# Router logits folded into the value and output projections of a gated attention block with a mixture of experts

## The edit

1. The router's matrix `w_red @ wg_n.T` is centred over its 256 rows. Its 8 columns stand behind the 256 columns of the value weights (`wkv_s`), and, multiplied by the gated `Wout`, behind those of `wout`. The value projection of a token block gives `x_n @ Wr` in 8 extra columns, scaled back by the first layer norm's deviation (`sig`) and kept in `lx`. The output projection gives the other share. Their sum with the bias share `bo`, times the second reciprocal deviation, is the logits.
2. The tail drops the normalised rows, their 8 transposes, the copies and the logits' own matmuls. It gains one small add per piece, a bias add and a multiplication on VectorE, and most of its VectorE steps run earlier.
3. The value projection of the 4 token blocks goes one block to a PSUM bank of 264 columns, with one more small eviction each. The two bank-pairs of context blocks stay.
4. `Late` computes the centred matrix, the gated `Wout` times it and the bias share, in steps of the first two batches of `project`.
5. Six small loads and the second batch's load are issued behind the first barrier, and one memset of the set-up moves from GpSimd to ScalarE.

```diff
-        psV = [... nc.psum_tensor(f"psV{p}", [P, 2, D], F32) for p in range(2)]
+        psV = [... nc.psum_tensor(f"psV{p}", [P, 2 * D], F32) for p in range(2)]
+        BLOCKS = ((0, 1), (2, 3), (4,), (5,), (6,), (7,))
 def first_loads(sp):
-            late.load(sp, *tail_weights)
-            load(sp, 1, 1)
 ...            # project, sync engine, after the barrier
+                late.load(sp, *tail_weights)
+                load(sp, 1, 1)
                 for b in range(B):
 ...            # project, gpsimd, rstd
+                    wait(pool, v_out, VN * (b - 1))
+                    pool.tensor_tensor(sig[p][:], ve[:], rs[:], ALU.mult).then_inc(sig_done, 1)
 ...            # project, scalar
-                    for t in range(4):
+                    act.wait_ge(sig_done, b + 1)
+                    for t, blocks in enumerate(BLOCKS):
+                        for n, block in enumerate(blocks):
                             ins = act.activation(vs[p][:, :, block, :, 0:DH], ...)
+                            if block >= NB:
+                                ins = act.activation(c["lx"][...], psV[t % 2][:, D:WX], ACT.Copy,
+                                                     scale=sig[p][:, block - NB:block - NB + 1])
 ...            # project, tensor
+                        if t == 2 and isinstance(b, int) and b == 0:
+                            pe.wait_ge(late.router_ready, 1)
+                                w = wkv_s[:, kc, D:2 * D + E] if block >= NB else wkv_s[:, kc, D:2 * D]
 def tail_vector(...):
-        dve.tensor_tensor(row[:, n:n + m, 0:D], p.bank(n)[:, 0:m * D]..., tl.xres[:, n:n + m, :], ALU.add)
+        dve.tensor_tensor(row[:, n:n + m, 0:D], of[:, :, 0:D], tl.xres[:, n:n + m, :], ALU.add)
+        dve.tensor_tensor(lg[:, n:n + m, :], of[:, :, D:WX], share, ALU.add).then_inc(p.read(j), 1)
+    def bias():
+        k.add(dve.tensor_tensor(lg[:], lg[:], c["bo"][:].unsqueeze(1).to_broadcast([P, NB, E]), ALU.add))
     def logits():
+        k.add(dve.tensor_tensor(lg[:], lg[:], bc(tl.rs[:]), ALU.mult))
         k.add(dve.tensor_reduce(lmax[:], lg[:], AX.X, ALU.max))
 def tail_tensor(...):
-                ins = pe.matmul(ps[:, m * D:(m + 1) * D], ..., c["wout"][:, k, :], ...)
-    elif j in T_PIECES:
-            ins = pe.transpose(ps[:, n * P:(n + 1) * P], tl.xres[:, n, k * P:(k + 1) * P], c["ident"][:])
-    elif j == LOGITS:
-                ins = pe.matmul(ps[:, n * E:(n + 1) * E], tl.hT[:, k, n * P:(n + 1) * P], c["wrg"][:, k, :], ...)
+                ins = pe.matmul(ps[:, m * 512:m * 512 + WX], ..., c["wout"][:, k, :], ...)
-def tail_copy(...): ...
-def normal(...): ...
 def attend(...):
-        TAIL_ROW = {(1, 10): 0, (1, 12): 1, (1, 14): 2, (3, 2): RANKS}
-        TAIL_COL = {(2, 9): T_PIECES[0], (2, 10): T_PIECES[1], (2, 12): LOGITS}
+        GROUPS = ((0,), (1,), (2, 3))
+        TAIL_ROW = {(1, 10): 0, (1, 12): 1, (1, 14): 2, (2, 12): 3}
-                TAIL_DVE = ((1, 10), (1, 11), (1, 12), (1, 13), (1, 14), (1, 15), (2, 1), (2, 1), (2, 2), (2, 5), (2, 13),
-                            (2, 14), (2, 14), (2, 15), (2, 15), (3, 1), (3, 1), (3, 2), (3, 2), (3, 3), (3, 4))
+                TAIL_DVE = ((1, 10), (1, 11), (1, 12), (1, 13), (1, 14), (1, 15), (2, 0),
+                            (2, 1), (2, 1), (2, 2), (2, 5), (2, 6), (2, 7), (2, 8), (2, 9), (2, 10), (2, 11), (2, 11), (2, 12),
+                            (2, 12), (2, 13), (2, 14))
 class Late:    # new: tensor(), vector(), keep_bias(); steps of batches 0 and 1 of project
+        if (p, u) == (0, 1):   # tensor
+            pe.wait_ge(self.scaled, 1)
+            # transposes of w_red and wg_n, as before
+        if (p, u) == (0, 3):
+                ins = pe.matmul(ps[:, 0:E], self.mean_w[:], self.wr[:, k, :], start=k == 0, stop=k == KC - 1)
+        if (p, u) == (1, 1):   # 4 transposes of the gated Wout
+        if (p, u) == (1, 3):   # 2 transposes of bout, 4 matmuls Wout x centred router
+        if (p, u) == (1, 5):   # 2 matmuls bout x centred router
 def experts(...):
-    PIECE_MID = {6: 0, 7: 2, 11: T_PIECES[0], 12: LOGITS, 13: RANKS}
-    PIECE_END = {6: 1, 11: T_PIECES[1]}
+    GROUPS = ((0,), (1,), (2,), (3,))
+    PIECE_MID = {6: 0, 7: 2, 11: 4}
+    PIECE_END = {6: 1, 7: 3}
```

More of the change, by code:

```diff
@@ L36 @@
 E, FF, GD = 8, 1024, 16
+WX = D + E
 FC = FF // P
@@ L192, in project @@
         psE = (pairT, pairQ)
-        psV = [s.enter_context(nc.psum_tensor(f"psV{p}", [P, 2, D], F32)) for p in range(2)]
+        psV = [s.enter_context(nc.psum_tensor(f"psV{p}", [P, 2 * D], F32)) for p in range(2)]
         w_in = sem("w_in")
@@ L209, in project @@
         BY_UNIT = {u: (u - 1,) for u in range(1, UN)}
-        BY_VALUE = {0: (5, 6), 1: (7, 8), 2: (9, 10), 3: (11,)}
+        BLOCKS = ((0, 1), (2, 3), (4,), (5,), (6,), (7,))
+        VN = len(BLOCKS)
+        BY_VALUE = {0: (5, 6), 1: (7, 8), 2: (9,), 3: (10,), 4: (11,)}
+        sig = [sb(f"sig{p}", [P, NB], F32) for p in range(2)]
+        sig_done = sem("sig_done")
         def early_bank(w):
@@ L331, in body @@
                             normalise(*after)
+                        if isinstance(i, int) and i == 0:
+                            late.vector(dve, p, u, wkv_s)
                         if last:
@@ L448, in body @@
                         ins.then_inc(qk_done, 1)
+                        if isinstance(i, int) and i == 0:
+                            late.tensor(pe, p, u)
                         if u == 2 and not last:
@@ L465, in body @@
                         if last:
-                            for w in BY_VALUE[t]:
+                            for w in BY_VALUE.get(t, ()):
                                 early(w)
[L468 to L472, removed]
                 def early(w):
@@ L654, in logits @@
     def logits():
-        dve.wait_ge(p.read(LOGITS), p.count(LOGITS))
+        k.wait(dve)
+        k.add(dve.tensor_tensor(lg[:], lg[:], bc(tl.rs[:]), ALU.mult))
+        k.wait(dve)
         k.add(dve.tensor_reduce(lmax[:], lg[:], AX.X, ALU.max))
@@ L707, in slot_ints @@
         assert k.n == N_T, k.n
-    return [lambda: x1(0), lambda: stats(0), lambda: x1(1), lambda: stats(1), lambda: x1(2), lambda: stats(2),
-            token, lambda: stats(3), mean, scalars, logits, differ, candidates, least, one_hot, total, inverse,
-            score, ranks, slot_sum, slot_ints]
+    return [part for j, group in enumerate(p.groups) for part in [lambda j=j: x1(j)] + [lambda n=n: stats(n) for n in group]] + [
+        token, bias, mean, scalars, logits, differ, candidates, least, one_hot, total, inverse, score, ranks, slot_sum, slot_ints]
 def tail_tensor(pe, c, tl, tb, p, j):
@@ L717, in tail_tensor @@
     ps = p.bank(j)
-    if j in X_PIECES:
+    if j < p.ranks:
         pe.wait_ge(tl.ot_done, KC * tb + KC)
-        for m in range(2 if j == 2 else 1):
+        for m, n in enumerate(p.groups[j]):
             for k in range(KC):
-                ins = pe.matmul(ps[:, m * D:(m + 1) * D], tl.ot[k][:, (j + m) * P:(j + m + 1) * P], c["wout"][:, k, :],
+                ins = pe.matmul(ps[:, m * 512:m * 512 + WX], tl.ot[k][:, n * P:(n + 1) * P], c["wout"][:, k, :],
                                 start=k == 0, stop=k == KC - 1)
-    elif j in T_PIECES:
-        pe.wait_ge(tl.hn_done, 2 * tb + 2)
-        k = j - T_PIECES[0]
-        for n in range(NB):
-            ins = pe.transpose(ps[:, n * P:(n + 1) * P], tl.xres[:, n, k * P:(k + 1) * P], c["ident"][:])
-    elif j == LOGITS:
[L730 to L733, removed]
     else:
@@ L744, in tail_tensor @@
     ins.then_inc(p.done(j), 1)
[L747 to L762, removed]
 def gates(act, tl, tb):
@@ L945, in pieces @@
         def pieces(b, kind):
[L947 to L953, removed]
+            return Pieces(GROUPS, lambda j: psA[rows_r.bank(kind, "tail", j)], lambda j: row_done, lambda j: row_read,
+                          lambda j: rows_r.count(b, kind, "tail", j), lambda j: rows_r.reused(b, kind, "tail", j))
         def iterate(eng, body):
@@ L1014, in body @@
                             if not first:
-                                sp.wait_ge(col_done, cols_r.count(b, kind, "tail", T_PIECES[1]))
+                                sp.wait_ge(row_read, rows_r.count(b, kind, "tail", len(GROUPS) - 1))
                             load_x(b)
@@ L1154, in body @@
                                         part()
-                            if last and (q, u) == (3, 5):
-                                dve.wait_ge(row_read, rows_r.count(b, kind, "tail", RANKS))
+                            if last and (q, u) == (3, 2):
+                                dve.wait_ge(row_read, rows_r.count(b, kind, "tail", len(GROUPS)))
                                 for part in tile_table(dve, c, tl, Count(tl.step), False):
@@ L1287, in body @@
                                     shift_rows(n + 1, psS[cols_r.bank(kind, "shift", q)], cols_r.reused(b, kind, "shift", q))
-                                if not first and (q, u) in TAIL_COL:
```

(61 more changed lines are left out.)

177 lines of the change are left out of this document (94 added, 83 removed).

## What the kernel has to compute

```python
x1 = x + tanh(g_xattn[0]) * attention(layernorm(x), ctx, Wq, Wkv, Wout, bout)
# attention: q = xn @ Wq; k, v = split(concat(ctx, xn) @ Wkv); 16 heads, causal over the tokens
#            softmax(q k / 4 + mask) v, heads joined, @ Wout + bout
h = layernorm(x1)                                  # (v + 1e-5) under the root
wg_n = wg / max(norm(wg, axis=1), 1e-4)            # wg: 8 x 16
logits = (h @ w_red) @ wg_n.T                      # w_red: 256 x 16
gates = softmax(logits); idx = argmax(gates); score = gates[idx]
out = x1 + tanh(g_ffn[0]) * (gelu(h @ w1[idx] + b1[idx]) @ w2[idx] + b2[idx]) * score
```

## The kernel as it stood

| what | value |
|---|---|
| time, median of 3 runs | 1155.74 us (1155.34 to 1156.58) |
| the profiled execution: time, span | 1154.8 us, 1153.0 us |
| granted TensorE clock, mean | 0.988 |
| PE busy | 1089.0 us, 94% |
| DVE, ACT, POOL busy | 820.7 us (71%), 704.5 us (61%), 368.5 us (32%) |
| idle of the row-score matmuls (L122) behind the row maxima (L129) | 20.3 us in 31 waits |
| idle of the key-score matmuls (L1226) behind the exponentials (L1180) | 7.2 us in 13 waits |
| TensorE in the tails: L728 transposes, L733 logits | 56 + 8 and 112 + 16 records |

### Profiler output for the unedited kernel

How to read it: one execution, slowest core, us unless ns; L and a number is a source line. 1 busy time by engine, 2 the same in 40 slices (tenths; PEclk the granted TensorE clock), 3 DMA queues, 4 the chain that set the end, 5 groups by cost and what they waited for, 6 DMA issues and landing times. The chain is left out here.

```text
span 1153.0 us, 28275 instructions
## 1 busy us (share of the span) xinstructions
PE 1089.0 (94%) x8590; PEld 612.4 (53%) x8591; DVE 820.7 (71%) x1405; ACT 704.5 (61%) x1574; POOL 368.5 (32%) x389
## 2 busy tenths in 40 slices
PE   6999998999989989999999999999998699999997
PEld 4656663444443444443344444444443489989996
DVE  5653558777877878878877887887785277676664
ACT  4555644677677677766766766766768544534442
POOL 4343430213414424423422442441443232211111
PEclk9999997999999999999999999999999999999999
DMA  5689997586667658567585596586621676687662
GB/s 192 260 258 343 320 272 190 111 142 141 141 120 150 141 116 149 108 156 142 108 175 120 103 171 146 99 149 128 144 64 53 222 239 211 204 261 239 232 229 91
DMA packets 98408, 197.15 MB, mean 171 GB/s; under 512 B 18397, under 2 KB 59039, under 8 KB 92192
## 3 DMA queue, kind: packets, MB, share of 16 engines
q1 hardware_dynamic: 94928, 187.77, 65.0%
q0 software_dynamic: 3408, 8.46, 2.0%
HBM read 136.71 MB, written 55.13 MB: 166 GB/s over the span
## 5 line engine op out<-in xcount | busy, mean ns | idle before, releaser
L129 DVE TENSOR_REDUCE nm<-psA 128x1 f32<-128x640 f32 x500 | 492.9, 1019 | 129.3 <-PE psA L124 126.9
L1180 ACT ACTIVATE wide<-psS 128x512 f32<-128x512 f32 (+1 forms) x896 | 452.7, 573 | 170.9 <-PE psS L1226 166.4
L1226 PE MATMUL psS<-W 104*128 104x512 bf16 (+3 forms) x1024 | 301.2, 343 | 8.7 <-ACT wide L1180 7.2
L1238 PE MATMUL psO<-wide,W 128*32 128x512 f32 (+3 forms) x2048 | 225.9, 524 | 2.7 <-POOL wide L1047 2.6
L122 PE MATMUL psA<-W 96*128 96x512 bf16 x500 | 193.5, 387 | 22.3 <-DVE nm L129 20.3
L1047 POOL TENSOR_SCALAR_AFFINE_SELECT wide<-wide 128x512 f32<-128x512 f32 x128 | 78.6, 635 | 360.2 <-ACT wide L1180 360.1
L1226 PEld LDWEIGHTS psS<-W 104*128 104x128 bf16 x1024 | 87.2, 98 | 182.6 <-ACT wide L1180 137.2
L1570 ACT ACTIVATE wide<-fH,b1T 128x128 f32<-128x128 f32 x312 | 89.3, 369 | 116.2 <-PE fH L1698 112.2
L123 PE MATMUL psA<-W 96*128 96x128 bf16 x500 | 150.6, 301 | 0.0
L1698 PE MATMUL fH<-hh,W 128*128 128x128 bf16 x1872 | 119.2, 221 | 2.8 <-DVE hh L1611 2.8
L1698 PEld LDWEIGHTS fH<-hh,W 128*128 128x128 bf16 x1872 | 112.4, 99 | 5.3 <-issue 3.5
(11 more groups left out here) (200 smaller groups left out, 1099.9 us busy)
## 6 DMA issues: line engine op xcount, KB each, us to landing
W<-w_split SPq DMA_DIRECT2D x39, 1024.0 KB
W<-qk_parts SPq DMA_DIRECT2D x192, 128.0 KB, 5.0
qk_parts<-part SPq DMA_DIRECT2D x16, 1152.0 KB, 7.1
v_quads<-vs SPq DMA_DIRECT2D x8, 2048.0 KB, 7.8
W<-v_quads SPq DMA_DIRECT2D x32, 512.0 KB, 6.8
stage<-in_L_ffn_w_dram SPq DMA_DIRECT2D x32, 512.0 KB, 4.6
W<-qk_parts SPq DMA_DIRECT2D x192, 64.0 KB, 4.4
w_split<-W SPq DMA_DIRECT2D x16, 512.0 KB, 5.2
```

The costliest lines, as they stand in the source:

```text
L129: return dve.tensor_reduce(c[f"nm{q % 2}"][:, i, h:h + 1], ps[:, 0:TM + (i + 1) * P], AX.X, ALU.max, negate=True)
L1180: act.activation(pr[g % 2][:, h, 512 * k:512 * k + width(bank)], psS[cols_r.bank(kind, "exp", q, u, k)][:, 0:width(bank)], ACT.Exp).then_i ...
L1226: ins = pe.matmul(ps[:, at:at + nq], ks[q][0:SROWS + MROWS, h, kb * P:(kb + 1) * P], qs[q][0:SROWS + MROWS, h, q0:T], start=True, stop=True)
L1238: ins = pe.matmul(psO[32 * h:32 * h + 32, q0:T], vq[q][:, kb, h, :], pr[g % 2][:, h, at:at + T - q0], start=kb == 0, stop=kb == KB - 1)
```

## Timing with the edit

Run time went down by 2.5%.

The changed kernel takes 1127.71 us (median of 4 runs, 1124.88 to 1129.73) against 1155.62 us; the ratio is 0.9754, interval 0.9733 to 0.9776. That is 27.9 us less, where 15 were forecast. The profiled execution took 1129.73 us, with a span of 1128.0 us and a mean granted clock of 0.984.

What follows compares the result with a forecast made beforehand. TensorE was taken to bound the attention stage. The terms -19 - 3 + 4 + 2 + 3 + 2 - 1 gave -12 us at its most cautious; with added terms partly hidden, -15 us was likelier: 1141 us, range 1131 to 1150.

Steps and rivals of the forecast that it cites:

- TensorE sets the pace in the attention stage: Attention stage, steady stretch: TensorE busy 76.29 of 80 us, so what leaves its stream should leave the time.
- The work that left TensorE's stream: Attention-stage tails: two transposed halves of 0.49 us and logits of 1.76, 2.74 us per tail, seven times, 19 us gained.
- ScalarE ... isn't what binds: Attention stage: ScalarE loses normalised rows and copies, some 3.8 us a batch, but this was given no gain.
- I give up 4 us: Third quad, attention stage: shorter steps turn part of the gain into waits for VectorE's row maxima, 4 us lost.
- The first stage: Before the attention stage: wider products, set-up products and smaller evictions cost time, an earlier start regains 1 us; some 6 us lost.
- wider products: Value projection on TensorE: 8 columns more, to 264, in 16 matmuls a batch, about 0.2 us each batch, 2 us in all.
- the set-up with its waits: First two batches: added set-up products on TensorE with their waits on VectorE cost 3 us.
- smaller evictions of v: Value projection: TensorE waits for more and smaller evictions of v, perhaps 2 us lost.
- 1 us gained at the start: Kernel start: transposes could begin some 3 us earlier, but the second batch's rows leave later; 1 us gained.
- The loads behind the barrier: Kernel start: eight issues moved behind the barrier let first transposes, waiting until 7.25 us, begin some 3 us earlier; 1 us counted.
- The expert stage: Expert stage: the work removed from TensorE's stream gives about 3 us more.
- The forecast's way to a slower kernel: Every third quad: chained VectorE steps, awaiting GpSimd's deviation, stall row maxima over 3 us; 1160 us; slower had chance 0.06.

## Review

### Why the prediction was right in its direction and wrong in size

The forecast was 1141 us, 1131 to 1150; the measured time is 1127.7 us, 27.9 us less than before. The main cause is as forecast in kind: TensorE sets the pace in the attention stage, and the change takes work out of its stream. With that work alone put back, a batch took 2.68 us more, of the 4.76 us that it had gained (91.20 to 86.44). The forecast had about 2.1 us net a batch: 15 us for the whole attention stage (19 less 4), which gave 33.8 us in the profiled executions. The steps that failed are two: it put ScalarE's lost work at nothing, where it is worth 0.93 us a batch, and it gave 4 us away to waits for row maxima, where those waits shrank and VectorE's earlier steps are worth 0.92 us a batch.

**The work that left TensorE's stream: right.** The forecast read 2.74 us a batch from the distances between starts, two transposed halves of 0.49 us and the logits with 1.76. With that work alone put back, as products whose results are not used, the batch grew by 2.68 us, from 86.44 to 89.12. Those distances, not the recorded durations (0.66 and 1.90 us), were the thing to read.

**"ScalarE ... isn't what binds": the step that failed first.** The forecast argued this from busy time, 53.94 of 80 us, and gave ScalarE's lost work no share of the gain. With its four normalised rows and its copies alone put back, at their old steps, the batch grew by 0.93 us and the kernel took 1132.4 us against 1127.7. The rows are two pairs of 1.08 us in successive steps, between exponentials that free the banks TensorE writes next; TensorE then stood 0.68 us in one step. The Trainium skill says the same in "Perfetto Trace Analysis", section "Optimizing Scalar/DVE Operations": engines that aren't saturated can still cause bubbles on others. The trace agrees: 0.65 to 0.69 us in six of the seven tails in the attention stage of the kernel before, and 1.07 us in the seventh.

**"I give up 4 us" for row maxima that come late: wrong in sign.** The forecast let VectorE's waits grow by 4 us, because its tail work was "packed" into the third of a batch's four quads. It was in fact spread out: one or two steps in each of steps 5 to 14 of that quad, in place of pairs of them from step 13 of the third to step 4 of the fourth quad. Two of TensorE's steps take 2.6 to 2.9 us from step 5 to 10, and 2.15 us at 13 and 14, with a longest maximum (1.22 us) close behind. With the old places alone put back, the batch grew by 0.92 us and the kernel took 1131.8 us; a wait of 1.02 us for a row maximum came back at the head of the fourth quad. All idle time of TensorE before the row scores had been 22.3 us and is 15.4.

The three parts put back together give 25.85 and 23.88 us for the two quads that the change touched, against 26.13 and 23.89 in the kernel before, and a time of 1153.9 us, level with it (ratio 0.9992, interval 0.9981 to 1.0003). So the gain of the attention stage, 33.8 us in the profiled executions, is stream, ScalarE's bunching and VectorE's placement, in the proportion 2.68 to 0.93 to 0.92. The 0.29 us a batch that didn't come back are for the most part one wait for a row maximum, 0.95 us in the kernel before and 0.72 in the changed one, ahead of which a VectorE step of 0.42 us was moved away; that is read from the traces and was not tested alone.

**The first stage: the sum came near by luck.** The forecast had 2 us for wider products, 3 us for the set-up with its waits, 2 us for smaller evictions of v and 1 us gained at the start, together some 6 us; the stage lost 6.8 us. But the evictions cost almost nothing: a batch in the loop of this stage went from 18.96 to 19.08 us, wider columns included. And the set-up cost more than the 3 us, by one wait: TensorE stood 3.07 us at the second step of batch 1 until VectorE had scaled `Wout`, and the granted clock was at its lower level (1.2 GHz) from about 40 us, in that wait, until 47 us. The wait cost 3.3 us and the clock 2.9 us in the profiled execution, by the starts of the same product in kernels with neither, with the wait alone and with both (47.91, 51.21 and 54.12 us). With that scaling done in batch 0 the attention stage started at 183.6 us, as in the kernel before (183.5), and the kernel took 1123.1 us.

**The loads behind the barrier: right.** The first transposes start at 4.82 us and not at 7.25, but of these 2.4 us part goes again to waits, as 1.66 us of TensorE for the value weights. The forecast was 1 us gained in all. With the loads back ahead of the barrier, batch 1's first set-up product came 1.0 us later (42.19 us against 41.16). The attention stage then began at 190.1 us against 190.3, since the clock was low for less time in that execution, and the kernel took 1128.6 us: 1 us is too little to show in the times.

**The expert stage: 3 us forecast, none found.** The stage takes 246.4 us against 244.4. The tail there has no transposes and logits either, but TensorE's waits in its first 153 us went from 11.1 to 14.5 us: for normalised rows (7.1 to 8.6 us) and for the first layer's weights (0 to 1.5 us). The granted clock had a mean of 0.97 over the stage against 0.98. Six more kernels ran this same stage in 242.6 to 245.3 us, so the 2 us lost lie within what one trace differs from another, while the 3 us gain shows in none of them. No run took the stage apart; why the gain is missing stays open.

The forecast's way to a slower kernel, that chained VectorE steps would stall the maxima by over 3 us a batch, didn't come: the waits for them in a batch fell.

### What to carry to other kernels

Where engines run in order and share small rings of banks, read the step, not the busy share: an engine at two thirds of its time still stops the busiest one where its extra work comes in a bunch ahead of the instruction that frees a bank. When work leaves a stream, count besides its own distance the waits that stood around it, each in its step of the timeline; here they were 1.88 of a batch's 4.76 us. And a small set-up step on another engine should stand early enough ahead of the product that awaits it: here moving one by a few steps, from batch 1 to batch 0, took 6.2 us out of the first stage.

### What the runs showed of the hardware that was not expected

Work put into TensorE's stream can cost more than its own length, through the clock. In the kernel with only TensorE's removed products put back, their results unused, the quads behind the logits took 23.02 us in two tails and 24.4 to 26.0 us in four others, and its ten runs spread over 12 us. The timeline of TensorE in that kernel at one of the four, and windows around it (the first number after POOL's is the granted clock):

```profile
697.37 0.24 PE L755 MATMUL psA<-oh,onesb 128*128 128x8 bf16 x4
...
698.35 2.37 PE L1201 MATMUL psA<-wout 128*128 128x8 f32 x16 [0.55 <-DVE nm L129]
700.57 0.59 PE L122 MATMUL psA<-W 96*128 96x512 bf16 x1
```

```profile
698.00:700.00 2.00, 1.65 (x14) 1.66 (x14) 0.79 (x5) 0.32 (x1) 0.00 (x0) 0.92 0.10 16
700.00:707.00 7.00, 7.00 (x34) 2.50 (x34) 3.38 (x8) 0.98 (x2) 1.22 (x2) 0.53 0.07 19
```

```profile
39.00:42.00 3.00, 0.84 (x4) 0.87 (x5) 2.46 (x9) 0.24 (x1) 1.15 (x1) 0.70 0.91 273
42.00:47.00 5.00, 5.00 (x14) 2.83 (x13) 0.67 (x2) 1.30 (x3) 0.11 (x1) 0.50 0.59 203
```

The kernel with all three parts put back stood just as long in the same place and kept a granted clock of 1.00 from 30 to 60 us. Six kernels have this wait in their traces; by the granted clock from 40 to 50 us they lost 3.4, 3.4, 1.7, 1.7, 1.7 and 0 us of work. A wait of this size is thus a risk to the clock in one execution and not in the next.
